# Where the first half of a batch's scores stands in TensorE's stream, in a fused decoder layer

**Trace summary.** The page is one execution under the profiler, slowest core; times in us unless marked ns, Lnnn a source line. Parts: engine busy times, 40 slices in busy tenths (PEclk is TensorE's granted clock), DMA queues, the critical chain, the costliest instruction groups (busy, mean ns, idle before and its releaser), DMA issues. The chain is left out here.

```text
span 653.3 us, 14962 instructions
## 1 busy us (share of the span) xinstructions
PE 596.7 (91%) x5231; PEld 517.0 (79%) x5231; DVE 430.0 (66%) x1187; ACT 423.6 (65%) x1510; POOL 309.5 (47%) x331
## 2 busy tenths in 40 slices
PE   2579899999999999999999999999999986998993
PEld 1467799889988998899889988998889875664661
DVE  3658765877686768686868686868665555484652
ACT  2237777777876786768677876777678663443551
POOL 3433564355437643663366346634643254245553
PEclk9869999999999999999999999999999998998997
DMA  5300000000000000000100000000000008334420
GB/s 161 93 17 9 22 2 1 14 18 2 1 15 25 26 2 19 28 18 2 30 18 17 2 14 17 17 3 1 17 18 2 2 33 248 91 85 128 134 80 8
DMA packets 24954, 23.49 MB, mean 36 GB/s; under 512 B 7008, under 2 KB 22498, under 8 KB 24881
## 3 DMA queue, kind: packets, MB, share of 16 engines
q1 hardware_dynamic: 20368, 14.91, 8.5%
q0 software_dynamic: 2784, 6.32, 2.6%
q10 hardware_dynamic: 1728, 1.32, 0.7%
HBM read 15.03 MB, written 7.95 MB: 35 GB/s over the span
## 5 line engine op out<-in xcount | busy, mean ns | idle before, releaser
L1021 ACT ACTIVATE prob<-bank,mneg 128x128 f32<-128x128 f32 x512 | 182.0, 376 | 81.8 <-DVE mneg L807 81.7
L551 POOL TENSOR_TENSOR prob<-prob,rden 128x512 f32<-128x512 f32 x128 | 130.7, 1041 | 107.2 <-DVE rden L814 106.9
L1021 ACT ACTIVATION_READ_ACCUMULATOR prob<-bank,mneg 128x1 f32 x512 | 109.8, 214 | 0.0
L1027 ACT COPY probT<-bank 128x512 f32<-128x512 f32 x128 | 76.8, 600 | 38.5 <-PE bank L1242 38.5
L807 DVE TENSOR_REDUCE mneg<-bank 128x4 f32<-128x512 f32 x128 | 80.4, 669 | 18.7 <-PE bank L1232 18.7
L1242 PE MATMUL bank<-ident,prob 128*128 128x128 f32 x512 | 78.6, 276 | 7.0 <-POOL prob L551 6.2
L492 POOL TENSOR_TENSOR rstd<-var_eps,neg_half 128x4 f32<-128x4 f32 x24 | 24.7, 1029 | 125.8 <-DVE var_eps L644 125.8
L1232 PE MATMUL bank<-kT,qT 64*128 64x128 f32 x1024 | 74.4, 285 | 2.3 <-issue 1.5
L1232 PEld LDWEIGHTS bank<-kT,qT 64*128 64x128 f32 x1024 | 62.2, 187 | 13.4 <-issue 11.6
L1242 PEld LDWEIGHTS bank<-ident,prob 128*128 128x128 f32 x512 | 60.9, 143 | 12.1 <-issue 7.5
L1264 PE MATMUL bank<-xwo,oT 128*128 128x128 f32 x512 | 64.2, 280 | 0.0
(11 more groups left out here) (194 smaller groups left out, 1338.7 us busy)
## 6 DMA issues: line engine op xcount, KB each, us to landing
prob<-routed SPq DMA_DIRECT2D x39, 128.5 KB
xin<-in_x_dram SPq DMA_DIRECT2D x8, 256.0 KB, 3.0
ctx_nat<-in_ctx_dram SPq DMA_DIRECT2D x8, 192.0 KB, 2.5
routed<-blank ACTq DMA_DIRECT2D x8, 128.5 KB
qT<-in_L_ffn_rt_gate_dram SPq DMA_DIRECT2D x1, 1024.0 KB
qT<-in_L_ffn_rt_up_dram SPq DMA_DIRECT2D x1, 1024.0 KB
out_dram<-probT,prob POOLq DMA_INDIRECT x39
prob<-in_L_xattn_Wq_dram SPq DMA_DIRECT2D x1, 512.0 KB, 7.0
```

What stands on the lines that cost most here:

```text
L551: nc.gpsimd.tensor_tensor(view, view, spread(rden[:, m % 2, c * NC:(c + 1) * NC], 2, S), ALU.mult)\
L1021: last = nc.scalar.activation(prob[:, m % 2, p * S:(p + 1) * S], score_bank(m, c)[:, i * S:(i + 1) * S], ACT.Exp, bias=mneg[:, m % 2, p:p ...
L1027: nc.scalar.copy(probT[:, m % 2, c * 512:(c + 1) * 512], made(r1, ("T", m, c))[:])\
```

**Starting point.**

- median of 3 runs: 656.29 us (655.6 to 657.82)
- the profiled execution: time, span of its instructions: 655.07 us, 653.3 us
- busy over the span: PE 91%, DVE 66%, ACT 65%, POOL 47%
- busy from 90 to 520 us: PE 423.6, DVE 301.7, ACT 319.7, POOL 210.7 of 430 us
- granted TensorE clock from 90 to 520 us: 1.00
- longest wait of PE in that stretch: for DVE act, line 778: 3.3 us in 6 waits

**Task.**

```python
q = hidden_states @ Wq
k = encoder_hidden_states @ Wk
v = encoder_hidden_states @ Wv
# to heads: b h s d
scores = jnp.einsum('bhsd,bhkd->bhsk', q, k) * scale
probs = jax.nn.softmax(scores, axis=-1)
out = jnp.einsum('bhsk,bhkd->bhsd', probs, v)
out = out.transpose(0, 2, 1, 3).reshape(B, S, H * Dh)
out = out @ Wo + bo
```

**Modification.** In beat 0 the call of the scores of heads 0 to 7 moves behind the piece of k or q, directly in front of the two P V groups. Beat 2's scores (heads 8 to 15) stay where they are. No other engine's stream is touched.

```diff
                 for b in range(NC):
                     if live(n):
                         turn_probs(n, b)
-                    if b % 2 == 0 and live(n + 1):
-                        scores(n + 1, b // 2)
+                    if b == 2 and live(n + 1):
+                        scores(n + 1, 1)
                     if b % 2 and live(n + 1):
                         make_v(n + 1, b // 2)
                     if qk_of(n, b):
                         make_qk(*qk_of(n, b))
+                    if b == 0 and live(n + 1):
+
+                        scores(n + 1, 0)
                     if b == 0 and live(n - 1):
                         prob_v(n - 1, 0)
                         prob_v(n - 1, 1)
```

**Effect.** The edit hardly moved the run time (+0.23%).

| | before | after |
|---|---|---|
| median of 42 runs each | 655.07 us | 656.78 us |
| the profiled execution: time, span | 655.07 us, 653.3 us | 659.18 us, 657.5 us |
| busy over the span | PE 91%, DVE 66%, ACT 65%, POOL 47% | PE 91%, DVE 65%, ACT 64%, POOL 47% |
| PE busy in 430 us of the loop (90 to 520 us before, 94 to 524 after) | 423.6 us | 420.8 us |
| from the transposes of batch 0 to those of batch 31 | 484.22 us | 485.14 us |

The ratio after to before is 1.0023, with a 95% interval of 1.0014 to 1.0032: the kernel became 0.9 to 2.1 us slower. The two spans differ by more, 4.2 us. In the profiled execution after, the granted TensorE clock rose from its lower to its upper level later, at 52.5 us instead of 48.5, and most of the difference lies before the loop. Whether the change has a part in that later rise is not known (see the end of the part on the prediction).

What follows compares the result with a forecast made beforehand. The prediction took TensorE's own stream to bound the kernel from 90 to 520 us. Joints at -1.5 us and waits at +2 us made about +0.5 us, hence 656.8 us, between 652 and 662.

Steps and rivals of the forecast that it cites:

- the likeliest case: Whole kernel: time changes by less than 0.3%, chance 0.38, against 0.27 for faster and 0.35 for slower by more.
- TensorE bounds the kernel, its joints are what moves: From 90 to 520 us TensorE is busy 98.5%, so only its matmuls and the joints between them set each batch's cost.
- thirty equal slots: Batches -1 to 28, thirty in all, in which the prediction said joints and waits can change.
- Joints gain 0.05 us a slot: Beat 0: 0.17 us goes behind the transposes, later joints cost part again; net gain 0.05 us a batch, 1.5 in all.
- The piece will wait 0.35 to 0.45 us for the copy of V in one slot of four, seven in all: Beat 0: the earlier piece needs the bank VectorE empties into V; about 2.8 us in all, partly slack.
- The exponentials do not move: Later scores would end near 310.5 us, before VectorE reaches their row maxima at 310.96, in the one batch read.
- the way to a slower end: Dear scores-to-P V joint, later exponentials and P V bank emptying: 0.15 us in each of thirty, 661 us; slower by over 0.3%: 0.35.
- a dear joint: Beat 0, from scores to P V: a costly joint, part of the slower case of 0.15 us a batch.
- Slack takes some of it back: Part of the about 2.8 us of waits for V's bank is slack other waits already held; the sum used 2 us.

**Why the prediction was right in its figure, and where its sum was wrong.**

The terms: A joint is the time from the start of the last matmul of one kind to the start of the first of the next; the piece is the piece of k or q of a beat; slot n, of four beats, runs from the transposes of the probabilities of batch n to those of batch n + 1, and the ramp is what comes before slot 0.

The measured outcome: the kernel became 0.23% slower (0.14 to 0.32%), 656.78 against 655.07 us in the medians, where 656.8 us, 0.5 us above the 656.29 us known then, was predicted, with a change of less than 0.3% as the likeliest case. **The main cause is that moving the scores behind the piece removes one 0.20 us joint between matmuls but exposes waits that the scores used to cover, and delays the first exponentials of the whole kernel.** In the loop over the batches seven slots became 0.21 us shorter, eight became 0.14 to 0.61 us longer, together +0.92 us (484.22 to 485.14). In the ramp the scores of batch 0 came one piece later: +0.70 us, read from two traces whose granted clock rose at the same point. 0.92 and 0.70 make 1.6 us; the medians differ by 1.7, with an interval of 0.9 to 2.1.

**656.8 us was met by luck.** The forecast change was +0.5 us and the measured one +1.7. The time agrees to 0.02 us because the median of before that the forecast started from, of three runs, was 1.2 us above that of 42 runs.

**TensorE bounds the kernel, its joints are what moves.** Right for the loop, too wide for the ramp. There ScalarE's chain, from the exponentials of batch 0 to the sigmoids of k, is what TensorE waits for: 0.65 us before, 1.30 us with the change. Moving the first scores of batch 0 alone, with everything else left as it was, brought the same 1.3 us of wait and a ratio of 1.0016 (1.0001 to 1.0031). The prediction counted slot -1, in which these scores stand, among thirty equal slots. That was a missing term of +0.7 us.

**Joints gain 0.05 us a slot.** This is the step that failed, by size. The prediction saw that scores behind transposes take 0.17 us more than an fp32r product there, and then took most of it back for the joint from piece to scores and for one from scores to P V that it called absent from the trace. The latter does stand in the trace of before, twice, in slots 29 and 30, which have no piece:

```profile
528.74 1.16 PE L1232 MATMUL bank<-kT,qT 64*128 64x128 f32 x16
529.83 1.97 PE L1253 MATMUL bank<-probT,V 128*64 128x128 f32 x32
```

In the single records it is 0.20 us, no more than the one from scores to the piece that it replaces, and 1.09 us from start to start is also what scores in front of the piece take. The joint from piece to scores is 0.21 us, as the one from piece to P V was. So nothing had to be taken back, and P V starts 0.19 to 0.20 us earlier in the twenty slots where no wait changed in front of it. In the traces every change of weight tile shape takes 0.20 to 0.21 us between matmul starts, and there were three in front of P V and are now two. Where the same move was made in beat 2, in front of the output product with its full tiles, the number stayed two, and what follows that product kept its place, 4.21 against 4.22 us behind the transposes. The Trainium skill, "TensorEngine Tiling (Array Packing)", section "Key Properties", says that changing the tiling mode drains the engine. The traces agree in so far as each change of shape has these 0.20 us beside it; that a drain is the mechanism was not shown.

**The piece will wait 0.35 to 0.45 us for the copy of V in one slot of four, seven in all.** Right in kind, close in size: in slots 7, 11, 15, 19 and 23 the piece started 0.69 to 0.76 us behind the transposes instead of 0.36. With that copy cut to 64 of its 512 columns, the rest of it left out, the slots fell from 0.14 to 0.21 us above before to 0.21 below, and the same cut in the order of before did nothing. So the wait costs 0.35 to 0.42 us there, and 0.14 to 0.21 net of the joint. It hit slot 27 too, where the short copy took back 0.49 us, but not slot 3. In all the short copy took back 2.49 us of the loop, where the prediction had 2.8 us, reduced to 2 for slack.

**The exponentials do not move.** Read from one slot, where VectorE was late anyway. In nine slots of the loop VectorE was waiting for the scores, and row maxima and exponentials came 0.7 to 1.1 us later. In six of them beat 0 is long enough, 5.4 to 5.8 us, and nothing waited for them. In slots 2 and 28 beat 0 is short, 4.4 us, and in slot 27 the scores start late as it is, at 2.3 us: there ScalarE's emptying of the P V bank was pushed too far, and the V product of the next beat waited for it, +0.42 us in beat 1 of each. The prediction had named this, together with a dear joint, as the way to a slower end, at 0.15 us in each of thirty slots; it is 0.42 us in three.

**Slack takes some of it back.** Right. In slots 9, 13, 17, 21 and 25 beat 0 became 0.21 us shorter and beat 1 as much longer, because the expert's down product waits there for VectorE's activation, which did not come earlier. In slots 4, 8, 12, 16, 20 and 24 beat 0 gained only 0.08 us, and beat 1 gave it back to the emptying of the P V bank, as beat 1 of slot 1 gave back 0.19 us. In slot 5 the next transposes wait 0.2 us longer for VectorE's copy of k. So of a joint gain in nearly every slot only seven slots kept theirs. With the move in those seven alone the loop took 482.68 us and the ratio was 0.9981 (0.9965 to 0.9997).

In the loop the terms that were off met each other. Without the wait for V the loop came out 1.57 us shorter than before, where the prediction had 1.5 us for joints; but that is 0.21 us in twelve slots, 0.9 us lost in slots 2, 27 and 28, and next to nothing in the other sixteen, not 0.05 us in each of thirty. With the 2.49 us of wait that makes the +0.92, near the forecast +0.5; the ramp's 0.7 us came on top. The reading of the mechanisms was better than the arithmetic.

What stays open: whether the change has a part in the later rise of the clock in the profiled execution after (at 52.5 us, 48.5 before). In the three traces in which the scores of batch 0 are moved it rose 3.4, 6.6 and 7.8 us behind the transposes of x of group 1 in the ramp, in the five in which they are not 3.4, 3.4, 3.8, 4.3 and 6.0. That overlaps, and settles nothing.

**What to carry to other kernels.**

On a full TensorE, count the changes of weight tile shape (full, half rows, half columns) in the order of the matmuls: each took 0.20 to 0.21 us from start to start here, where matmuls of one shape followed each other after 0.11 to 0.12, and an order with no full-tile product between two partial-tile ones had one fewer. Before moving work that waits for nothing behind work that claims a buffer, look at every phase of the loop, and not at one: here the same edit was -0.21 us in seven slots and up to +0.61 us in others, and made in the former alone it took the ratio to 0.9981 (0.9965 to 0.9997). And look at the ramp apart: here another engine's chain set the time there, and a delay of its first input was paid in full, 0.7 us.

**What the runs showed of the hardware that was not expected.**

The full price of a joint is not always at the joint. From scores to the output product the first matmul starts 0.20 us behind the last score, and the second again 0.21 us behind the first, where 0.11 us is its normal pitch. From transposes to an fp32r product the first matmul starts after 0.03 us and the second 0.20 us behind it, where 0.12 us is the pitch. So a joint has to be measured over two or three matmuls.

The weight load tells a change of shape as well. In the loop of before, the load for the first matmul of the next kind starts 0.10 to 0.12 us ahead of that matmul where the shape stays (piece to output product, piece to transposes; from transposes to the V product it is 0.03), and 0.002 us ahead of it, as the median, where the shape changes (transposes to scores, scores to piece, piece to P V). That is an observation beside the 0.20 us; no run separates it from them.

In the loop the same slot repeats across executions to a few hundredths of a us (the loop of before took 484.22 us, that with only slot -1 moved 484.42, that of before with the short copy of V 484.51), while whole executions spread over 5 to 7 us. In the eight traces the first transposes of probabilities start at 60.4 to 64.3 us, and what follows those of batch 31 takes 106.1 to 108.8 us; in both parts the granted clock changes between its two levels, 1.2 and 2.4 GHz, at different times. In the first 60 us it was at the lower one for 17 to 24 us.
